# One pool of seven PSUM banks for the scores and all other stages, with the bank of every unit read from a table

## What was changed

Banks 0, 1, 2, 4, 5, 6 and 7 form one pool. Within a window that reaches from the first score unit of the first sequence to head 13 of the last, any unit may take any of the seven; before and after it the scores keep to banks 0 to 2 and the rest to the other four. When the program is built, the banks that a unit may take are sorted by when they were last given out, and a digit of the table `AGES` says which of them it takes (0 is the one given out longest ago, 3 the fourth). A unit waits for whoever had its bank before it: for the exponential, if that was a score unit, or else for the count of emptied units of that bank. The scratch tile `masked` has its slots in turn, with a wait of VectorE on its own row-maximum unit four places earlier. The orders of all engines and all the arithmetic stay.

```diff
--- before.py
+++ after.py
@@ -281,8 +281,18 @@
     },
 }
 
-UNITS = {"m": 2, "h": 4, "out": 1, "qk": 1, "gl": 1, "gr": 1, "t": 2, "a": 3, "nm": 1, "v": 1, "wp": 1, "yx": 2}
-RING = (4, 5, 6, 7)
+UNITS = {"m": 2, "h": 4, "out": 1, "qk": 1, "gl": 1, "gr": 1, "t": 2, "a": 3, "nm": 1, "v": 1, "wp": 1, "yx": 2, "s": 3}
+RING = (0, 1, 2, 4, 5, 6, 7)
+SCORES = 3
+AGES = {
+    "lead": ("00001000000000000010110000000010000001000000000000001000000002000002000000000002"),
+    "first": ("000002010000201100000200001100000003333333343000000000000000100000000400220000000000100000"
+             "000110000000000000001001000001010000020100002011030201000000"),
+    "body": ("200000001000302200002000000003020100001000000033333330000011100003020000000010000010010000"
+             "0010000000333001000013110000001000333343330200000033330000000100002000000000"),
+    "final": ("200000100100100010000001000000000000003020103022010000033020000000002000020110000000000200"
+             "0000000001100"),
+}
 
 
 def units_of(s):
@@ -433,7 +443,7 @@
         gt = sb("gt", [P, QH, 4, 2, TB], F16)
         gtt = sb("gtt", [P, P], F16)
         maxima = sb("maxima", [P, H // QH, P], F16)
-        masked = sb("masked", [P, len(RING), T], F16)
+        masked = sb("masked", [P, 4, T], F16)
         nmt = sb("nmt", [QH * TB, P], F16)
         pt = sb("pt", [P, 2, SCOLS])
         pt_l = sb("pt_l", [P, 2, SCOLS], F16)
@@ -609,11 +619,26 @@
             return a.rearrange("(o n) -> o n", o=1)
 
         parts = [("lead", -1), ("first", 0), *(("body", b) for b in range(1, B - 1)), ("final", B - 1), ("tail", B)]
-        first_unit, units = {}, 0
+        first_unit, places = {}, []
+        last, owner, uses_of = [-1] * len(RING), [None] * len(RING), [0] * len(RING)
+        first_scores, last_scores = ("s", 0, 0), ("s", H - 3, B - 1)
         for name, b in parts:
+            began = len(places)
             for s in ORDER["tensor"][name]:
-                first_unit[(*s[:-1], b + s[-1])] = units
-                units += units_of(s)
+                stage = (*s[:-1], b + s[-1])
+                first_unit[stage] = len(places)
+                for i in range(units_of(s)):
+                    if stage == first_scores or first_scores in first_unit and last_scores not in first_unit:
+                        banks = range(len(RING))
+                    elif s[0] == "s":
+                        banks = (i,)
+                    else:
+                        banks = range(SCORES, len(RING))
+                    r = sorted(banks, key=lambda bank: last[bank])[int(AGES[name][len(places) - began])]
+                    places.append((r, uses_of[r], owner[r]))
+                    last[r], owner[r] = len(places), (stage, i)
+                    if s[0] != "s":
+                        uses_of[r] += 1
 
         class Part:
 
@@ -623,25 +648,27 @@
 
             def unit(self, stage, i=0):
 
-                n = first_unit[(*stage[:-1], self.b + stage[-1])] + i
-                return n % len(RING), n // len(RING)
+                return places[first_unit[(*stage[:-1], self.b + stage[-1])] + i]
 
             def bank(self, stage, i=0):
                 return ps[:, RING[self.unit(stage, i)[0]], :]
 
             def room(self, eng, stage, i=0):
 
-                r, uses = self.unit(stage, i)
-                if uses > 0:
+                r, uses, before = self.unit(stage, i)
+                if before is not None and before[0][0] == "s":
+                    (_, h, b), j = before
+                    eng.wait_ge(s_exp, (b * H + h) * 3 + j + 1)
+                elif before is not None:
                     eng.wait_ge(work_taken[r], uses)
 
             def full(self, eng, stage, i=0):
-                r, uses = self.unit(stage, i)
+                r, uses, _ = self.unit(stage, i)
                 eng.wait_ge(work_full[r], uses + 1)
 
             def taken(self, eng, stage, i=0, then=None):
 
-                r, uses = self.unit(stage, i)
+                r, uses, _ = self.unit(stage, i)
                 if then is None or self.unit(then)[0] != r:
                     eng.wait_ge(work_taken[r], uses + 1)
 
@@ -1099,7 +1126,7 @@
                         exponentials_low(act, n - 2, j)
                     act.wait_ge(s_s_ps, n * 3 + j + 1)
                     c = slice(col, col + width)
-                    a.activation(pt[:, h % 2, c], ps[:, j, 0:width], ACT.Exp).then_inc(s_exp, 1)
+                    a.activation(pt[:, h % 2, c], part.bank(s, j)[:, 0:width], ACT.Exp).then_inc(s_exp, 1)
 
             def take_max_rows(part, s, b, qd):
                 part.full(act, s)
@@ -1311,11 +1338,10 @@
                     pe.wait_ge(s_low[h // QH % 2], uses(b, h // QH) * 32)
                 for j, (blocks, first, _) in enumerate(SBANK):
 
-                    if n > 0:
-                        pe.wait_ge(s_exp, (n - 1) * 3 + j + 1)
+                    part.room(pe, s, j)
                     for kb in blocks:
                         col, width = REGION[kb]
-                        dst = ps[:, j, col - first:col - first + width]
+                        dst = part.bank(s, j)[:, col - first:col - first + width]
                         keys = slice(kb * P, kb * P + P)
                         pe.matmul(dst, k1(h)[:, keys], q1(h)[:, kb * P:T], start=True, stop=False)
                         pe.matmul(dst, k2(h)[:, keys], q2(h)[:, kb * P:T], start=False, stop=False)
@@ -1713,11 +1739,16 @@
             def row_maxima(part, s, b, h):
                 for i, blocks in enumerate(((3,), (2, 0), (1,))):
                     part.full(dve, s, i)
+                    n = (b * H + h) * 3 + i
+                    slot = n % 4
+                    if masked_by_dve(b, h):
+                        n -= 4
+                        part.taken(dve, ("a", n // 3 % H, n // 3 // H - part.b), n % 3)
                     for ib in blocks:
                         col = 384 if len(blocks) == 2 and ib == 0 else 0
                         top = max_column(h, ib)
                         if masked_by_dve(b, h):
-                            ins = d.tensor_tensor_reduce(masked[:, part.unit(s, i)[0], col:col + (ib + 1) * P],
+                            ins = d.tensor_tensor_reduce(masked[:, slot, col:col + (ib + 1) * P],
                                                          part.bank(s, i)[:, col:col + (ib + 1) * P], causal_row[:, T - (ib + 1) * P:T],
                                                          1.0, -3.0e38, ALU.add, ALU.max, top)
                         else:
```

## The computation

```python
def ffn(x, W1, b1, W2, b2, scale):            # LoRA-like weights drawn from 16 tokens of each sequence
    lt = x[:, 1:17]; even, odd = lt[:, ::2], lt[:, 1::2]
    m1 = (even[:, :4, :, None] * odd[:, :4, None, :]).reshape(B, 512, 128)
    m2 = (even[:, 4:, :, None] * odd[:, 4:, None, :]).reshape(B, 128, 512)
    h = gelu(x @ W1.T + scale * einsum('bsd,bhd->bsh', x, m1) + b1)
    return h @ W2.T + scale * einsum('bsh,boh->bso', h, m2) + b2

def attention(x):                              # 16 heads of 64, causal
    q, k, v = rmsnorm(x @ Wq, qw), rmsnorm(x @ Wk, kw), x @ Wv
    gate = softplus(einsum('bthd,hd->bht', k, u_n) / sqrt(D))
    bias = -dist * softplus(omega) * slopes * gate[:, :, None, :]      # -inf above the diagonal
    return softmax(q @ k.T / sqrt(D) + bias) @ v @ Wproj

x = x + 0.5 * ffn(layernorm(x))                # x: (8, 512, 128) float32
x = x + attention(layernorm(x))
x = x + 0.5 * ffn(layernorm(x))
```

## Baseline

| of the kernel before | |
|---|---|
| time, median of 3 | 755.38 us |
| profiled execution: time, span | 754.96 us, 753.2 us |
| TensorE (PE) busy | 729.2 us (97%) |
| VectorE (DVE) busy | 655.4 us (87%) |
| ScalarE (ACT) busy | 643.3 us (85%) |
| GpSimd (POOL) busy | 645.4 us (86%) |
| granted TensorE clock | 1.0 of full speed |
| chain that ended last | PE 63%; ACT 17%; DVE 12%; issue 5%; POOL 3% |
| matmuls of scores (lines 1320, 1321, 1322) | 512 each |
| matmuls of row maxima (line 1294) | 512, 299 ns mean, 3.1 us idle before them |
| matmuls of weighted sums (each of three lines) | 1280, 193 ns mean |
| exponentials of scores (ACT, line 1102) | 384, 175.1 us busy |

### One profiled run, no edit

The page is one execution under the profiler, slowest core; times in us unless marked ns, Lnnn a source line. Parts: engine busy times, 40 slices in busy tenths (PEclk is TensorE's granted clock), DMA queues, the critical chain, the costliest instruction groups (busy, mean ns, idle before and its releaser), DMA issues.

```text
span 753.2 us, 25090 instructions
## 1 busy us (share of the span) xinstructions
PE 729.2 (97%) x9279; PEld 523.1 (69%) x9279; DVE 655.4 (87%) x2128; ACT 643.3 (85%) x1428; POOL 645.4 (86%) x760
## 2 busy tenths in 40 slices
PE   6789999999999999999999999999999999999997
PEld 4347667677768766787667777577776776677775
DVE  7889789988888798987989879888889879899986
ACT  8878798888988799888998889987998879986764
POOL 6738889898998999989998999989899898996791
DMA  6233315251345406333253423454043431435231
GB/s 176 41 93 80 73 36 138 58 113 33 73 99 100 101 3 125 77 87 87 44 104 63 102 64 72 87 102 103 14 104 84 100 87 26 105 73 113 61 58 29
DMA packets 98561, 60.05 MB, mean 80 GB/s; under 512 B 73566, under 2 KB 85344, under 8 KB 98440
## 3 DMA queue, kind: packets, MB, share of 16 engines
q1 hardware_dynamic: 98280, 57.93, 35.3%
q10 hardware_dynamic: 160, 0.52, 0.3%
HBM read 4.74 MB, written 2.10 MB: 9 GB/s over the span
## 4 chain that ended last, share of the span: by engine, by line
PE 63%; ACT 17%; DVE 12%; issue 5%; POOL 3%; DMA 0%; POOLq 0%; ACTq 0%; DVEq 0%
PE ps L1147 11%; PE ps L1149 10%; PE ps L1148 10%; PE ps L1294 8%; PE ps L1320 7%; PE ps L1321 7%; PE ps L1276 4%; ACT qk L1077 4%; DVE masked L1720 3%; PE ps L1322 3%; DVE ss L1684 2%; ACT pt L1102 2%; ACT qkn L1016 2%; ACT sq L1015 2%; ACT hid L1003 2%
## 5 line engine op out<-in xcount | busy, mean ns | idle before, releaser
L859 POOL TENSOR_TENSOR pt_l<-pt 128x512 f16<-128x512 f32 x366 | 320.2, 904 | 38.5 <-ACT pt L1102 38.2
L1720 DVE CUSTOM_DVE_ANT_0 masked<-ps,causal_row 128x512 f16<-128x512 f32 x480 | 205.8, 486 | 27.5 <-PE ps L1294 26.5
L1102 ACT ACTIVATE pt<-ps 128x512 f32<-128x512 f32 (+1 forms) x384 | 175.1, 534 | 16.6 <-PE ps L1322 16.4
L1320 PE MATMUL ps<-qk 128*128 128x512 f16 (+3 forms) x512 | 146.6, 299 | 0.1
L1321 PE MATMUL ps<-qk 128*128 128x512 f16 (+3 forms) x512 | 146.5, 299 | 0.0
L885 POOL TENSOR_TENSOR qkn<-qkn,rs 128x512 f32<-128x512 f32 x128 | 131.0, 1052 | 13.4 <-ACT rs L1027 12.8
L1147 PE MATMUL ps<-v_buf,pt 128*128 128x65 f16 x1280 | 129.7, 193 | 1.4 <-POOL pt_l L859 0.5
L1148 PE MATMUL ps<-v_buf,pt 128*128 128x65 f16 x1280 | 129.7, 193 | 0.0
L1149 PE MATMUL ps<-v_buf,pt_l 128*128 128x65 f16 x1280 | 129.5, 193 | 0.0
L1147 PEld LDWEIGHTS ps<-v_buf,pt 128*128 128x128 bf16 x1280 | 118.0, 98 | 6.7 <-issue 3.4
L1148 PEld LDWEIGHTS ps<-v_buf,pt 128*128 128x128 bf16 x1280 | 117.5, 98 | 1.8
(11 more groups left out here) (225 smaller groups left out, 1943.4 us busy)
## 6 DMA issues: line engine op xcount, KB each, us to landing
qk<-qk SPq DMA_DIRECT2D x128, 128.0 KB, 2.4
qk<-qk SPq DMA_DIRECT2D x62, 256.0 KB, 3.7
x_in<-in_L_attn_x SPq DMA_DIRECT2D x8, 256.0 KB, 3.1
out<-x_out SPq DMA_DIRECT2D x7, 256.0 KB, 2.3
qk<-qk SPq DMA_DIRECT2D x1, 1024.0 KB, 7.4
qk<-gtt SPq DMA_DIRECT2D x64, 8.0 KB
qk<-nmt SPq DMA_DIRECT2D x64, 2.0 KB
y_hl<-ytt SPq DMA_TRANSPOSE x62, 3.1
```

The lines of the kernel that those rows point to most:

```text
L859: g.tensor_tensor(pt_l[:, h % 2, c], pt[:, h % 2, c], pt_h[:, h % 2, c], ALU.subtract).then_inc(s_pt_l, 1)
L1102: a.activation(pt[:, h % 2, c], ps[:, j, 0:width], ACT.Exp).then_inc(s_exp, 1)
L1320: pe.matmul(dst, k1(h)[:, keys], q1(h)[:, kb * P:T], start=True, stop=False)
L1720: ins = d.tensor_tensor_reduce(masked[:, part.unit(s, i)[0], col:col + (ib + 1) * P], part.bank(s, i)[:, col:col + (ib + 1) * P], causal_r ...
```

## Forecast, written ahead of the run

The prediction took TensorE issue to bound the middle batches, about 86.3 of 88.8 us. Regaining 0.6 us a batch, about 3.5 us over six, plus 1 us in first and last batch gave 755.4 - 4.5 = 751 us, range 742 to 759.

## On the chip

New time over old: 0.9965, so close to no change.

The changed kernel takes 753.33 us (median of 9 runs, 751.01 to 754.3), the kernel before 755.49 us beside it: the ratio is 0.9965, with a 95% interval of 0.9956 to 0.9974 (it is estimated from all runs and is not exactly the quotient of the two medians, 0.9971). By the medians it is faster by 2.2 us, half of the 4.5 us that were forecast. The profiled execution took 753.93 us with a span of 752.1 us. That is only 1.0 us less than the profiled execution of the kernel before (754.96 us), so what the two traces show beside each other adds up to 1.0 us and not to 2.2.

A forecast was written before the change was run, and what follows sets the result against it.

The forecast's parts named there:

- the 4.5 us that were forecast: Whole kernel: about 3.5 us less over six middle batches plus 1 us in first and last batch.
- TensorE is the limit in the middle batches: Middle batches: about 86.3 of 88.8 us a batch is TensorE issue, and the change removes no work.
- short stalls hidden under the ends of its matmuls: Middle batches: some 2.5 us a batch of short TensorE stalls, covered by the pipelined ends of the matmuls.
- the stretch of the q, k and v projections: Middle batches: the stalls lie mostly there, where ScalarE is busy 25.37 of 25.68 us.
- units would wait less for their bank: Middle batches: work units wait less for ScalarE and VectorE to empty banks; 0.6 of 2.5 us a batch comes back.
- the strongest way to lose: Scores wait behind slow emptiers, emptiers behind late scores: 0.7 us a batch more, 760 us; chance of slower 0.25.
- 1 us from the first and the last batch: First and last batch: a gain of 1 us, added to about 3.5 us from the six middle batches.
- the 751 of the forecast: Whole kernel: 755.4 - 4.5 = 751 us, range 742 to 759; chance of faster 0.58.

## Review

### Why the direction was right and the size was half

The main cause of the measured outcome, 2.2 us faster, is that the pool ended short waits of TensorE for a bank and so gained about 3.2 us (751.46 us with the pool and the old places in the lead, against 754.68 us with the old places everywhere; in the traces 2.8 us of this lie in the six middle batches), and that the new places in the lead took back 1.9 us of it, mainly through TensorE's granted clock (753.33 us against 751.46 us).

- The prediction said that TensorE is the limit in the middle batches and loses only some 2.5 us of 88.8 to short stalls hidden under the ends of its matmuls, so that little could be won. This held. Summed over the starts of neighbouring matmuls beyond their usual distance, the trace before has 1.9 to 2.2 us a batch of such stalls, and the starts show them: 0.47 us between two 512-column matmuls where 0.22 is usual.
- It placed these stalls mostly in the stretch of the q, k and v projections where ScalarE is nearly always busy. This was wrong: only 0.6 us a batch lie in that stretch of 25.7 us. The rest is spread over the batch. In the changed kernel the 0.6 us are gone in five of the six batches.
- It said that units would wait less for their bank, 0.6 us a batch. The mechanism was right; the size was 0.44 us a batch in the changed kernel (six batches took 528.40 us instead of 531.04), 0.3 in a kernel with the pool in the middle batches alone. It is a difference of two larger terms. The order of the 9279 matmuls is the same before and after, so their starts can be compared one by one. Over the six batches the steps to row maxima, turned heads, hidden layers and output products became 2.4, 2.1, 1.9 and 1.4 us shorter, and smaller steps 0.5 us. But the steps to the scores became 3.0 us and those to the weighted sums 2.9 us longer, the latter since their one bank outside the pool is now emptied too late by VectorE (0.42 us in every batch). So 1.4 us a batch came back and 1.0 us of new stalls was added: the stall was moved more than it was removed.
- It named, as the strongest way to lose, score units that wait behind slow emptiers. These waits came, 0.4 to 1.1 us in four of the six middle batches. There a score unit sat in the bank of a value projection, which VectorE empties only after it has waited up to 1.8 us for the load of the next sequence. They cost part of the gain, not all of it.
- It expected 1 us from the first and the last batch. This term was too large. With the pool in the first and the last batch alone the kernel took 754.49 us, against 754.68 us with the old places everywhere: no difference that can be told. In the traces the first batch gained 0.7 to 1.2 us where the lead was the old one, and the last one, with what follows, took 74.7 us instead of 74.0; there TensorE is idle for 1.2 us once, ahead of the weighted sums, until VectorE has emptied the bank outside the pool.
- The step that failed is the one it did not take: it saw nothing in the lead. There the table ends a wait of 0.57 us for a bank, TensorE is early, and the wait for GpSimd's normalised rows grows from 1.41 to 2.06 us. Behind it the granted clock was at 1.2 GHz instead of 2.4 for 6.8 us in the profiled execution, 512-column matmuls started 0.43 us apart instead of 0.22, and the first exponential came 1.2 us late. Three runs show it. The new places in the lead alone gave 756.3 us against 754.68; the old places there in the changed kernel gave 751.46 against 753.33; and three useless products put into the longer wait, all new places kept, gave 751.25. The mean clock was 0.995 in four of nine executions of the changed kernel and in six of eleven of that with the new lead alone, but in one of 21 of the kernel before, in none of eleven with the old places everywhere and in none of the five with the useless products.
- Without this loss the time is 751.3 to 751.5 us, near the 751 of the forecast. That is partly luck: the pool gave 3.2 us of the 4.5, and another 0.9 us came from a kernel that has the new code with the old places everywhere (754.68 us, where the kernel before took 755.6 us; ratio 0.999, interval 0.9981 to 0.9999). The prediction had no term for it, and its cause is not shown.

What stays open: the middle batches alone gave 1.5 us and the ends alone 0.2, while both together gave 3.2. In the kernel with the pool in the middle alone the executions at a clock of 1.0 took 751.68 to 753.75 us; two more with a mean clock of 0.995, in spite of the old lead, took 754.67 and 754.9 us, and where their low stretch lay was not recorded. The load of the next sequence may play a part: in all four traces with the pool in the middle the slowest load took 4.35 to 4.47 us, and the longest middle batch (89.0 to 89.2 us) is the one in which it fell. No run changed the load alone. Why the old lead, too, fell to the lower clock in some executions, mostly for a shorter time, was not tried either. And the clock may not be the whole of the loss in the lead: with the new lead alone, four executions at a mean clock of 0.998 took 755.84 to 756.44 us, with the old places everywhere three at the same clock 755.39 to 755.8 us.

### What to carry to other kernels

When an engine is nearly full, look for its stalls in the distances of starts and not in idle time, and count on the next wait to appear as soon as one is gone: a buffer that joins a common pool also joins the waits of every engine that empties it, so ask what else stands in the order ahead of the emptying instruction. Removing a wait ahead of another one that is set from elsewhere saves nothing and makes one longer gap; on TensorE, in a thinly filled start, such a gap can cost more than the wait did, through the clock, and a few useless products in it can be cheap (here three of them, in a wait of 2.06 us, brought the time from 753.33 to 751.25 us).

### What the hardware showed that was not expected

A change of 0.65 us in one wait (1.41 to 2.06 us) was enough to make a long stretch at the lower clock frequent (a mean clock of 0.995 in 10 of 20 executions with the new lead and no added products, in one of 32 on the same chip with the old lead and the old places); a short one was already common (0.997 to 0.999 in twelve of 21 executions of the kernel before). The low level came in stretches of 3.4 or 6.8 us in the profiled executions that had one. 6.8 us of it cost only 1.6 us of time by the end of the stretch (a group of turned heads 1.71 us late, of which 0.13 us were there at the wait), since TensorE was not full there: 5.03 of 6.90 us busy in the same stretch of the kernel before. Whether it came changed from one execution to the next of the same kernel: of nine of the changed kernel one kept 1.0 and took 751.01 us, four with a mean clock of 0.997 or 0.998 took 752.2 to 753.3 us, and four with 0.995 took 753.3 to 754.3 us.
